# Slot numbers scattered in two parts around the second half of the first gathers, and dense steps dealt evenly over the first layer

## The chip, the cores and the metric

The kernel runs on one core of one Trainium2 chip. The metric is the device time of one execution in microseconds (us). Engines are named as in the profile: PE (TensorE matmul), PEld (TensorE weight load), DVE (VectorE), ACT (ScalarE), POOL (GpSimd), SP (SyncE, which only issues transfers here).

## The reference

`x` has 50,000 nodes with 128 features. There are 12,500 edges `src -> dst`, sorted by `dst`, each with one of 8 types. The result is two residual blocks, each followed by a layer norm over the features:

```python
x = _layernorm(x + _L0_gnn_ref(x, ...))      # embedding, then two relational layers
x = _layernorm(x + _L1_gnn_ref(x, ...))      # one relational layer with means by type, then attention over the edges
```

Each relational layer is, for all nodes, a dense product with a 128x128 matrix (`self_loop` or `root`), and, for the edges, a message `h[src] @ W[etype]` scaled by an edge coefficient and summed over the edges with the same `dst`. The first two layers have `W[r] = sum_b w_coe[r, b] * bases[b]` with 4 bases. The last part scores each edge, takes a softmax over the edges of a node (and the node itself), and sums the weighted rows. A node without incoming edges only needs the dense products and the norms.

## The kernel before, in words

**Two kinds of work.** The *dense* work takes all 50,000 nodes as if none had an edge, in blocks of 384 rows: load, transpose, three products, two norms, store. It is cut into 137 dense steps (`DENSE_STEPS`), software pipelined: one dense step moves several blocks by one stage each, on SP, PE, ACT and DVE (the functions `dense(k)` of these engines). The *edge* work takes the 12,500 edges, padded to 98 tiles of 128, in 25 groups of four tiles (the last has two), through three layers of messages and the attention. Only nodes with incoming edges have their rows replaced at the end, by a scatter into `out` (L612).

**Edge layers.** A step `(l, s)` of layer `l` does the transposes of group `s+1` (PE L711 for source rows, L724 for node rows), the products of group `s` (PE L735 and L753, four bases of coefficients times source rows, which DVE L1270 has multiplied in `CBM`, 128x2048), the segment sums (DVE L1313), the rows of the group (PE L767) and the transposes back of group `s-1` (PE L778). Layer 0 reads rows of `x` that POOL gathers by `src` into `G` and by the first edge of each node into `XD`. Its results go to the table `h_d`, by slot (the place of the node among the edges), and layer 1 gathers from `h_d` by `slot_i`. Layer 2 gathers from `y_d`, the attention from `l_d`, with the same slots.

**Slots.** `sm_d` in memory maps a node to its slot. It is filled with a number out of bounds, then POOL scatters `iota_i` into it at `lead_i` (L570, 98 indirect transfers, one for each tile), and later looks up `slot_i` at `src_i` (L582, another 98). A look-up needs every scatter to have landed.

**The order on POOL**, written out by hand: the gathers of groups 0 to 11 of layer 0 (for each group four of `G`, four of `XD`); the 98 scatters; a wait until all have landed (L574); a wait for `relation_done` (L576), as the gathers from group 12 on write into parts of `G` and `XD` that hold the indices, weights and intermediate results of the preparation; the gathers of groups 12 to 24 (100 transfers); the look-ups of the first `EARLY = 3` groups (12 transfers); a wait until all of `h_d` is stored; then, for each group of layer 1, its gather from `h_d` and after it the look-ups of group `g + EARLY`:

```python
            for g in range(NG[1]):
                g_.wait_ge(slots_found[g % EARLY], sum(GRP[1][j][1] for j in range(g % EARLY, g + 1, EARLY)) * 16)
                gather("h", g, h_d, slot_i, g3, slot_bound)
                if EARLY + g < NG[1]:
                    look_up(EARLY + g)
```

**Dense steps and their places.** `DENSE` (L270) gives how many dense steps stand in each step of a layer, and `schedule()` (L249) writes the list `ITEMS`, which PE, ACT, DVE and SP all follow. Before, layer 0 has 3 or 4 in each step up to step 11 (45 dense steps) and 1 or 2 from step 12 on (19); "between" layers 0 and 1 stand 2, layer 1 has 37, layer 2 has none, and the 32 that are left stand beside the scores of the attention.

**The relation matrices** of layer 2 are made in an item of their own, "relations", ahead of step 5 of layer 0: PE transposes them (L795), ACT copies them (L1015), PE multiplies them (L801), ACT copies the products into `V[2]` (L1018). `V[2]` holds until then the coefficients of layer 1, which DVE has worked out in steps 0 to 3 (L1419) and which SP stores at the same item (L495). ACT waits for the landing of that store (L1012) before any of its copies. It ends the item by writing zeros over 6144 columns of `XD` (L1019), where the weights lay.

Of the kernel before, what the change touches and what calls it, by code (L numbers as in the profile page):

```python
# [6 lines left out]
def gnn_program(nc, x, src, dst, etype, W_emb, b_emb, bases, w_coe, self_loop, bn_gamma, bn_beta,  # L7
# [6 lines left out]
    f32, bf16, i32, u8 = mybir.dt.float32, mybir.dt.bfloat16, mybir.dt.int32, mybir.dt.uint8  # L14
    ALU, ACT, AX = mybir.AluOpType, mybir.ActivationFunctionType, mybir.AxisListType

    P = 128
    N, D = x.shape
    E = src.shape[0]
    R = comp.shape[0]  # L20
# [4 lines left out]
    T = -(-E // P)  # L25
# [13 lines left out]
    HALF = 15  # L39


    NT = N // P
# [16 lines left out]
    with ctx:  # L59
# [19 lines left out]
        sm_d = dram("sm_d", (N, 1), i32)  # L79
# [4 lines left out]
        def places(buf, rows, widths):  # L84
            o, a = 0, []
            for w in widths:
                a.append(buf[0:rows, o:o + w])
                o += w
            assert o <= buf.shape[1], (o, buf.shape)
            return a  # L90

        G = sb("G", [P, T * D])
        g3 = G[:, :].rearrange("p (t f) -> p t f", f=D)
        XD = sb("XD", [P, T * D])
# [15 lines left out]
        ident = sb("ident", [P, P])  # L110
# [17 lines left out]
        lead_i = sb("lead_i", [P, T], i32)  # L128
        slot_i = sb("slot_i", [P, T], i32)
# [45 lines left out]
        IP = P // PART  # L175
        LATE = 4 * (HALF - 3)
        RELW, BT_cols = XD[:, LATE * D:(LATE + 2 * R) * D], XD[:, (LATE + 2 * R) * D:(LATE + 2 * R + IP) * D]
# [3 lines left out]
        OHU, nrm_late = OHU_f[0:T, :].bitcast(u8), nrmL_f[0:T, :]  # L181
        SR, CT, CB = SR_f[0:PART * R, :], CT_f[0:PART * NB, :], CB_f[0:PART * R, :]
        LATE_END = LATE + 2 * R + IP
        ei_f, big_f, iota_f, ef_f = places(G[:, 4 * (HALF - 3) * D:4 * HALF * D], P, [4 * P, NT, T, 4 * P])
        ei, big_i, iota_i = ei_f[0:T, :].bitcast(i32), big_f.bitcast(i32), iota_f.bitcast(i32)
        FU, TU = TYP[0][0:T, 0:P], TYP[1][0:T, 0:P]
        ef = ef_f[0:T, :]

# [9 lines left out]
        BK = [ctx.enter_context(nc.psum_tensor(f"BK{k}", [P, 512], f32)) for k in range(8)]  # L198


        EARLY = 3

# [12 lines left out]
        slots_set, slots_found = sem("slots_set"), [sem(f"slots_found{k}") for k in range(EARLY)]  # L217
# [49 lines left out]
                items.append(("scores", 3, g, rest[k[0]:k[1]]))  # L267
            return items

        DENSE = {0: lambda s: 3 + int(s % 2 == 0) if s < 12 else 1 + int(s % 3 == 0), "relations": 0, "between": (0, 2, 2), 1: lambda s: 1 + int(s % 3 == 0), 2: lambda s: 0}  # L270
        ITEMS = schedule()

        def first_products(s):
# [81 lines left out]
        def _(sp):  # L355
# [77 lines left out]
            def before(l, s):  # L433
                if l == 2:
                    for g in ((0, 1) if s == -1 else (s + 2,)):
                        if g < NG[l]:
                            load_types(g)
                if s + 1 >= NG[l]:
                    if l < 2:
                        next_coefficients(l, s)  # L440
                    return
                n, t0, w, c = group(l, s + 1)
                k = (s + 1) % 2
                if l == 0:
                    if s == 0:
                        sp.wait_ge(parts_taken, 9)
                        sp.dma_start(wr_d, SR).then_inc(parts_stored, 16)
                        sp.wait_ge(score_columns, 1)
                    if s == 1:
                        sp.wait_ge(parts_stored, 16)  # L450
                        for j in range(PART):
                            sp.dma_start(cut(Wr[j * IP:(j + 1) * IP, :], D), wr_d[j * R:(j + 1) * R, :].rearrange("r (i o) -> i r o", o=D)
                                         ).then_inc(parts_moved, 16)
                    if s >= 1:
                        sp.wait_ge(products_made, n - 1)
                    sp.dma_start(CR[k][:, 0:c], ch_d[:, t0 * P:t0 * P + c]).then_inc(bias_rows[k], 16)
                    next_coefficients(l, s)
                    landed(sp, "x", s + 1)
                    sp.dma_start(xs_d[t0 * P:t0 * P + c, :].rearrange("(t p) f -> p t f", p=P),
                                 g3[:, t0:t0 + w, :]).then_inc(x_kept[(s + 1) % 4], 16)  # L460
                if l == 1:
                    sp.wait_ge(products_made, n - 1)
                    if s == -1:
                        sp.wait_ge(nodesT_stored, NG[0] * 16)
                        sp.wait_ge(table_stored, NG[0] * 16)
                        for j in range(4):
                            sp.wait_ge(x_kept[j], uses(j, 4, NG[0]) * 16)
                    sp.dma_start(XDT[n % 2][:, 0:c], hT_d[:, t0 * P:t0 * P + c]).then_inc(nodesT_loaded[k], 16)
                    next_coefficients(l, s)
                    if s >= 1:  # L470
                        sp.wait_ge(rows_taken, n - 1)
                    sp.dma_start(cut(XS[k][:, 0:c], D), xs_d[t0 * P:t0 * P + c, :].rearrange("(t p) f -> p t f", p=P)
                                 ).then_inc(x_back[k], 16)
# [16 lines left out]
                                 xd3[:, t0:t0 + w, :]).then_inc(y_stored, 16)  # L490

            for kind, l, s, steps in ITEMS:
                if kind == "relations":
                    sp.wait_ge(coefs1_ready, 1)
                    sp.dma_start(cb_d[1].rearrange("b (t e) -> t b e", e=P), cut(TM, P)).then_inc(coefs1_stored, 16)  # L495
                if kind == "step":
                    before(l, s)
                if kind == "step" and l == 0:
                    after(l, s)
                for k in steps:  # L500
                    dense(k)
                if kind == "step" and l:
                    after(l, s)
# [10 lines left out]
        def _(g_):  # L514
# [46 lines left out]
            def first_gathers(g):  # L561
                gather("x", g, x, src_i, g3, node_bound)
                gather("node", g, x, lead_i, xd3, node_bound)
# [2 lines left out]
            for g in range(HALF - 3):  # L566
                first_gathers(g)
            g_.wait_ge(table_filled, 32)
            for t in range(T):
                g_.indirect_dma_start(  # L570
                    out=sm_d, out_offset=bass.IndirectOffsetOnAxis(ap=lead_i[:, t:t + 1], axis=0),
                    in_=iota_i[:, t:t + 1], in_offset=None,
                    bounds_check=node_bound, oob_is_err=False).then_inc(slots_set, 16)
            g_.wait_ge(slots_set, T * 16)  # L574
            g_.wait_ge(flags_stored, 32)
            g_.wait_ge(relation_done, 3)  # L576
            for g in range(HALF - 3, NG[0]):
                first_gathers(g)

            def look_up(g):  # L580
                for t in range(GRP[1][g][0], sum(GRP[1][g])):
# [301 lines left out]
        def _(act):  # L883
# [62 lines left out]
            for q in range(8):  # L946
                act.wait_ge(bases_combined, q + 2)
                nc.scalar.copy(SR[:, q * 512:(q + 1) * 512], BK[(0, 7)[q % 2]][0:PART * R, :]).then_inc(parts_taken, 1)
            act.wait_ge(dense_weights, 7)
            act.wait_ge(coefs_stored, (3 + 8) * 16)  # L950

# [57 lines left out]

            for kind, l, s, steps in ITEMS:  # L1010
                if kind == "relations":
                    act.wait_ge(coefs1_stored, 16)  # L1012
                    act.wait_ge(weight_products, 4)
                    for k in range(2):
                        nc.scalar.copy(WrT[:, k * 4 * D:(k + 1) * 4 * D], BK[k][:, :]).then_inc(act_weights, 1)  # L1015
                    act.wait_ge(weight_products, 5)
                    for k in range(2):
                        nc.scalar.copy(V[2][:, k * 4 * D:(k + 1) * 4 * D], BK[2 + k][:, :]).then_inc(relation_done, 1)  # L1018
                    nc.scalar.activation(XD[:, LATE * D:LATE_END * D], ident[:, 0:1].broadcast_to([P, (LATE_END - LATE) * D]),  # L1019
                                         ACT.Copy, scale=0.0).then_inc(relation_done, 1)  # L1020
                if kind == "step":
                    if s + 1 < NG[l]:
                        transposed(l, s + 1)
                    if l == 1 and 0 <= s - 1 <= NG[1]:
                        deviation(s - 1)
                    if l == 0 and 0 <= s < NG[0]:
                        take_rows(l, s)
                    if l == 0 and 0 <= s - 1 < NG[0]:
                        take_back(l, s - 1)
                    if l == 0 and 0 <= s < NG[0]:  # L1030
                        nodes(l, s)
                for i, k in enumerate(steps or [None]):
                    if k is not None:
                        dense(k)
                    if i == 0 and kind == "step" and l and 0 <= s < NG[l]:
                        nodes(l, s)
                if kind == "step":
                    if l == 2 and 0 <= s - 1 < NG[l]:
                        take_back(l, s - 1)
                    if l == 1 and 0 <= s - 1 <= NG[1]:  # L1040
                        normalize(s - 1)
# [523 lines left out]
```

## Time and profile before

| | |
|---|---|
| Median of 3 runs | 1425.29 us (1419.4 to 1425.37) |
| Profiled execution, its own time | 1424.22 us |
| Its span in the trace | 1422.5 us |
| PE busy | 1177.3 us, 83% |
| DVE busy | 985.1 us, 69% |
| POOL busy | 882.4 us, 62% |
| ACT busy | 723.4 us, 51% |

All starts below are counted from the start of the span; 1.7 us of the execution's time lie outside of it. "Busy" of POOL is the time in which it issues an indirect transfer, that is, writes its descriptors; the gap of 0.30 us between two of them is counted as idle with the releaser "issue". A row of the timeline has start, duration, engine, line, operation, what it writes and reads, the number merged, and in brackets the idle time before it and what ended that.

### The profile page before, as it was taken

Reading aid. Unit: us, or ns where it says so; the run is one execution under the profiler, and the core shown is the slowest. Engines: PE = TensorE matmul, PEld = TensorE weight load, DVE = VectorE, ACT = ScalarE, POOL = GpSimd, SP = SyncE. Lnnn points to the kernel's source line nnn. Section 1 sums busy time; section 2 is a strip of 40 time slices with the busy share of each in tenths; the row PEclk is TensorE's granted clock in tenths of the full one; section 3 lists DMA queues with packets and bytes.
Section 4 is the critical chain, followed back from the end, with each engine's and each line's share of the span. In section 5 each row is a group of like instructions: output and inputs, shape, how many; then the busy total and the mean of one; then the engine's idle time right before and its main releaser. Section 6 shows DMA issues by size and latency. Waiting matters only on the chain.

```text
span 1422.5 us, 20348 instructions
## 1 busy us (share of the span) xinstructions
PE 1177.3 (83%) x5820; PEld 784.8 (55%) x5820; DVE 985.1 (69%) x2628; ACT 723.4 (51%) x1977; POOL 882.4 (62%) x811
## 2 busy tenths in 40 slices
PE   0499789979999879999999799999999788339760
PEld 0266556647666646655556555555556566238650
DVE  6877545646565549998889676666665688679760
ACT  0257667747665737777778812222223578414330
POOL 6777777777778377777770177760000777407775
PEclk9889999989999989999999889999999799559995
DMA  6377747767887646777765312221211233103311
GB/s 156 83 247 231 177 108 155 178 165 219 252 252 217 187 129 196 213 214 214 214 197 187 113 46 60 68 66 50 51 50 52 70 109 110 57 22 94 100 64 34
DMA packets 192228, 192.46 MB, mean 135 GB/s; under 512 B 30489, under 2 KB 153279, under 8 KB 191878
## 3 DMA queue, kind: packets, MB, share of 16 engines
q1 hardware_dynamic: 163406, 168.20, 40.7%
q0 software_dynamic: 25184, 21.18, 6.0%
q10 hardware_dynamic: 3528, 1.77, 0.5%
q8 instruction: 49, 0.80, 0.2%
q14 instruction: 61, 0.50, 0.1%
HBM read 142.58 MB, written 66.19 MB: 147 GB/s over the span
## 4 chain that ended last, share of the span: by engine, by line
POOL 43%; PE 32%; issue 15%; DVE 5%; ACT 3%; DMA 2%; POOLq 0%; DVEq 0%; ACTq 0%
POOL G L556 18%; PE BK L745 12%; POOL sm_d L570 7%; POOL out L612 7%; POOL slot_i L582 6%; PE BK L753 4%; POOL XD L556 4%; PE BK L767 3%; PE BK L735 3%; PE BK L724 1%; PE BK L783 1%; PE BK L711 1%; PE BK L778 1%; PE BK L671 1%; PE BK L694 1%
## 5 line engine op out<-in xcount | busy, mean ns | idle before, releaser
L556 POOL DMA_INDIRECT G<-l_d,slot_i x98 | 101.7, 1038 | 176.5 <-issue 176.5
L753 PE MATMUL BK<-CBM,V 128*128 128x512 f32 (+1 forms) x400 | 182.0, 598 | 0.0
L745 PE MATMUL BK<-CBM,V 128*128 128x512 f32 (+1 forms) x400 | 173.3, 586 | 0.0
L556 POOL DMA_INDIRECT G<-y_d,slot_i x98 | 114.3, 1167 | 90.1 <-issue 90.1
L1270 DVE TENSOR_TENSOR CBM<-CBM,EW 128x2048 f32<-128x2048 f32 (+1 forms) x50 | 112.6, 2251 | 79.1 <-ACT EW L955 78.1
L1313 DVE TENSOR_TENSOR_SCAN EW<-FLG,EW,BK 128x512 f32<-128x512 uint8 x96 | 120.5, 1255 | 52.9 <-PE BK L753 26.9
L612 POOL DMA_INDIRECT out<-CBM,lead_i x98 | 99.0, 1010 | 81.7 <-ACT CBM L1059 52.1
L671 PEld LDWEIGHTS BK<-KC,pT 128*128 128x128 f32 x782 | 108.4, 201 | 74.4 <-issue 64.7
L671 PE MATMUL BK<-KC,pT 128*128 128x129 f32 x782 | 118.0, 289 | 30.3 <-DVE Z L1247 30.2
L1289 DVE SCALAR_TENSOR_TENSOR CBM<-TYP,EW 128x512 f32<-128x512 uint8 (+1 forms) x200 | 122.9, 676 | 28.4 <-PE BK L745 27.6
L556 POOL DMA_INDIRECT G<-in_x,src_i x98 | 117.4, 1197 | 32.3 <-issue 29.6
L556 POOL DMA_INDIRECT G<-h_d,slot_i x98 | 106.5, 1086 | 48.9 <-issue 48.9
L582 POOL DMA_INDIRECT slot_i<-sm_d,src_i x98 | 117.3, 1197 | 29.9 <-issue 29.9
L745 PEld LDWEIGHTS BK<-CBM,V 128*128 128x128 f32 x400 | 76.6, 191 | 93.4 <-issue 75.9
L931 ACT ACTIVATE Z<-Z,small 128x128 f32<-128x128 f32 x391 | 127.3, 392 | 0.0
L556 POOL DMA_INDIRECT XD<-in_x,lead_i x98 | 108.7, 1110 | 29.9 <-issue 29.9
L570 POOL DMA_INDIRECT sm_d<-G,lead_i x98 | 107.3, 1095 | 29.9 <-issue 29.9
L753 PEld LDWEIGHTS BK<-CBM,V 128*128 128x128 f32 x400 | 75.5, 194 | 89.4 <-issue 88.9
L966 ACT ACTIVATE EW<-EW,b2c 128x512 f32<-128x512 f32 (+1 forms) x25 | 17.8, 713 | 208.6 <-DVE EW L1313 208.6
L1247 DVE SCALAR_TENSOR_TENSOR Z<-BK,small,bcB 128x128 f32<-128x128 f32 x391 | 113.2, 345 | 8.5 <-DMA out<-Z 3.7
L694 PE MATMUL BK<-xT,M 128*128 128x384 f32 (+1 forms) x262 | 112.1, 511 | 0.3
L700 PE MATMUL BK<-hT,M 128*128 128x384 f32 (+1 forms) x262 | 111.2, 508 | 0.0
(315 smaller groups left out, 2564.6 us busy)
## 6 DMA issues: line engine op xcount, KB each, us to landing
CBM<-cb_d SPq DMA_DIRECT2D x48, 1024.0 KB, 7.2
XB<-in_x SPq DMA_DIRECT2D x130, 192.0 KB
out<-Z SPq DMA_DIRECT2D x130, 192.0 KB, 2.0
xs_d<-G SPq DMA_DIRECT2D x24, 256.0 KB, 7.0
hT_d<-EW SPq DMA_DIRECT2D x24, 256.0 KB
h_d<-EW SPq DMA_DIRECT2D x24, 256.0 KB
EW<-hT_d SPq DMA_DIRECT2D x24, 256.0 KB, 4.3
EW<-xs_d SPq DMA_DIRECT2D x24, 256.0 KB, 7.6
```

What stands on the lines that cost most here:

```text
L556: g_.indirect_dma_start(out=to[:, t, :], out_offset=None, in_=table, in_offset=bass.IndirectOffsetOnAxis(ap=idx[:, t:t + 1], axis=0), boun ...
L570: g_.indirect_dma_start(out=sm_d, out_offset=bass.IndirectOffsetOnAxis(ap=lead_i[:, t:t + 1], axis=0), in_=iota_i[:, t:t + 1], in_offset=None,
L582: g_.indirect_dma_start(out=slot_i[:, t:t + 1], out_offset=None, in_=sm_d, in_offset=bass.IndirectOffsetOnAxis(ap=src_i[:, t:t + 1], axis= ...
L612: g_.indirect_dma_start(out=out, out_offset=bass.IndirectOffsetOnAxis(ap=lead_i[:, t0 + t:t0 + t + 1], axis=0), in_=OT[g % 4][:, t * D:(t ...
L671: nc.tensor.matmul(bank[:, t * (D + 1):(t + 1) * (D + 1)], pT[q % 3][:, t * D:(t + 1) * D], KC[:, :], start=True, stop=True)
L694: nc.tensor.matmul(BK[5][:, 0:n * D], M[0][:, :], xT[q % 3][:, 0:n * D], start=True, stop=True).then_inc(h1_made, 1)
L745: last = nc.tensor.matmul(u, V[2][:, r * D:(r + 1) * D], TYPED[q % 3][:, r % B * 512:r % B * 512 + c], start=False, stop=(r == R - 1))
L753: last = nc.tensor.matmul(u, V[l][:, b * D:(b + 1) * D], cb[:, b, :], start=False, stop=(b == B - 1))
L931: last = nc.scalar.activation(o, o, ACT.Copy, scale=rs2[q % 2][:, t:t + 1])
L1247: last = nc.vector.scalar_tensor_tensor(out=Z[y][:, t * D:(t + 1) * D], in0=norm_bank(q)[:, t * (D + 1):t * (D + 1) + D], scalar=rs1[q % 2 ...
L1289: nc.vector.scalar_tensor_tensor(out=TYPED[q % 3][:, r % B * 512:r % B * 512 + c], in0=TYP[g % 2][:, 0:c], scalar=float(r), in1=HM[:, 0:c] ...
L1313: nc.vector.tensor_tensor_scan(SUM[n % 2][:, 0:c], FLG[:, t0 * P:t0 * P + c], source, first, ALU.mult, ALU.add).then_inc(sums_ready, 1)
```

## The change

The 98 scatters of slot numbers are split: 49 stand where all stood, and 49 behind the gathers of groups 12 to 24, followed by the wait for their landing. The look-ups of six groups rather than three stand ahead of layer 1. The numbers that are scattered are kept in `slot_i` itself until it is overwritten by the look-ups, as their old place is overwritten by a gather of the second half. Dense steps of layer 0 are dealt 2 or 3 to each step (63 in all, 64 before), and 4 stand between layers 0 and 1 (2 before), so that 31 are left for the scores. SP stores the coefficients of layer 1 in step 4, and ACT waits for that store only ahead of its copies into `V[2]`. The zeros are written in two parts: 4096 columns in the preparation, 2048 at the relations.

```diff
@@ -181,8 +181,9 @@
-        ei_f, big_f, iota_f, ef_f = places(G[:, 4 * (HALF - 3) * D:4 * HALF * D], P, [4 * P, NT, T, 4 * P])
-        ei, big_i, iota_i = ei_f[0:T, :].bitcast(i32), big_f.bitcast(i32), iota_f.bitcast(i32)
+        ei_f, big_f, ef_f = places(G[:, 4 * (HALF - 3) * D:4 * HALF * D], P, [4 * P, NT, 4 * P])
+
+        ei, big_i, iota_i = ei_f[0:T, :].bitcast(i32), big_f.bitcast(i32), slot_i
@@ -198,7 +199,7 @@
-        EARLY = 3
+        EARLY = 6
@@ -267,7 +268,7 @@
-        DENSE = {0: lambda s: 3 + int(s % 2 == 0) if s < 12 else 1 + int(s % 3 == 0), "relations": 0, "between": (0, 2, 2), 1: lambda s: 1 + int(s % 3 == 0), 2: lambda s: 0}
+        DENSE = {0: lambda s: 2 + int(s % 3 == 0), "relations": 0, "between": (0, 4, 2), 1: lambda s: 1 + int(s % 3 == 0), 2: lambda s: 0}
@@ -490,11 +491,11 @@
             for kind, l, s, steps in ITEMS:
-                if kind == "relations":
+                if kind == "step":
+                    before(l, s)
+                if kind == "step" and (l, s) == (0, 4):
                     sp.wait_ge(coefs1_ready, 1)
                     sp.dma_start(cb_d[1].rearrange("b (t e) -> t b e", e=P), cut(TM, P)).then_inc(coefs1_stored, 16)
-                if kind == "step":
-                    before(l, s)
@@ -566,16 +567,21 @@
             g_.wait_ge(table_filled, 32)
-            for t in range(T):
-                g_.indirect_dma_start(
-                    out=sm_d, out_offset=bass.IndirectOffsetOnAxis(ap=lead_i[:, t:t + 1], axis=0),
-                    in_=iota_i[:, t:t + 1], in_offset=None,
-                    bounds_check=node_bound, oob_is_err=False).then_inc(slots_set, 16)
-            g_.wait_ge(slots_set, T * 16)
+
+            def enter_slots(tiles):
+                for t in tiles:
+                    g_.indirect_dma_start(
+                        out=sm_d, out_offset=bass.IndirectOffsetOnAxis(ap=lead_i[:, t:t + 1], axis=0),
+                        in_=iota_i[:, t:t + 1], in_offset=None,
+                        bounds_check=node_bound, oob_is_err=False).then_inc(slots_set, 16)
+
+            enter_slots(range(T // 2))
             g_.wait_ge(flags_stored, 32)
             g_.wait_ge(relation_done, 3)
             for g in range(HALF - 3, NG[0]):
                 first_gathers(g)
+            enter_slots(range(T // 2, T))
+            g_.wait_ge(slots_set, T * 16)
@@ -946,6 +952,7 @@
                 nc.scalar.copy(SR[:, q * 512:(q + 1) * 512], BK[(0, 7)[q % 2]][0:PART * R, :]).then_inc(parts_taken, 1)
+            nc.scalar.activation(BT_cols, ident[:, 0:1].broadcast_to([P, IP * D]), ACT.Copy, scale=0.0)
             act.wait_ge(dense_weights, 7)
@@ -1009,15 +1016,14 @@
                 if kind == "relations":
-                    act.wait_ge(coefs1_stored, 16)
                     act.wait_ge(weight_products, 4)
                     for k in range(2):
                         nc.scalar.copy(WrT[:, k * 4 * D:(k + 1) * 4 * D], BK[k][:, :]).then_inc(act_weights, 1)
                     act.wait_ge(weight_products, 5)
+                    act.wait_ge(coefs1_stored, 16)
                     for k in range(2):
                         nc.scalar.copy(V[2][:, k * 4 * D:(k + 1) * 4 * D], BK[2 + k][:, :]).then_inc(relation_done, 1)
-                    nc.scalar.activation(XD[:, LATE * D:LATE_END * D], ident[:, 0:1].broadcast_to([P, (LATE_END - LATE) * D]),
-                                         ACT.Copy, scale=0.0).then_inc(relation_done, 1)
+                    nc.scalar.activation(RELW, ident[:, 0:1].broadcast_to([P, 2 * R * D]), ACT.Copy, scale=0.0).then_inc(relation_done, 1)
```

## Rows read from the trace of the kernel before

**Rows 1.** The chain that ended last, in order of time, at the ends of POOL's stretch

```profile
471.14 11.33 issue
...
706.04 7.15 DMA G<-h_d,slot_i
```

**Rows 2.** Groups of POOL's instructions, 159.44 to 464.3 us

```profile
L570 POOL DMA_INDIRECT sm_d<-G,lead_i x98 | 107.3, 1095 | 29.9 <-issue 29.9
L556 POOL DMA_INDIRECT G<-in_x,src_i x50 | 61.5, 1231 | 17.6 <-issue 14.9 <-DMA sm_d<-G,lead_i 2.7
L556 POOL DMA_INDIRECT XD<-in_x,lead_i x50 | 55.2, 1104 | 15.2 <-issue 15.2
L582 POOL DMA_INDIRECT slot_i<-sm_d,src_i x12 | 14.7, 1226 | 3.7 <-issue 3.7
```

**Rows 3.** POOL's timeline, ends of its stretches

```profile
159.44 1.04 POOL L570 DMA_INDIRECT sm_d<-G,lead_i  x1 [0.30 <-issue]
...
298.96 1.04 POOL L556 DMA_INDIRECT G<-in_x,src_i  x1 [2.69 <-DMA sm_d<-G,lead_i]
...
463.23 0.99 POOL L582 DMA_INDIRECT slot_i<-sm_d,src_i  x1 [0.30 <-issue]
482.47 1.00 POOL L556 DMA_INDIRECT G<-h_d,slot_i  x1 [18.25 <-issue]
484.90 1.00 POOL L556 DMA_INDIRECT G<-h_d,slot_i  x1 [1.43 <-issue]
```

**Rows 4.** Timelines of DVE and POOL, issues that met a DVE product

```profile
593.04 2.29 DVE L1270 TENSOR_TENSOR CBM<-CBM,EW 128x2048 f32<-128x2048 f32 x1 [1.11 <-ACT EW L955]
...
594.28 1.92 POOL L582 DMA_INDIRECT slot_i<-sm_d,src_i  x1 [0.30 <-issue]
...
425.56 3.12 POOL L556 DMA_INDIRECT XD<-in_x,lead_i  x1 [0.30 <-issue]
...
430.29 1.24 POOL L556 DMA_INDIRECT G<-in_x,src_i  x1 [0.30 <-issue]
```

**Rows 5.** Line L1270, its instructions from 159 to 464 us

```profile
L1270 DVE TENSOR_TENSOR CBM<-CBM,EW x19: 1226/2293/2350, 191.3 to 459.5; 128x2048 f32<-128x2048 f32 x18, 128x1024 f32<-128x1024 f32 x1
```

**Rows 6.** Timelines of PE and ACT around the relations

```profile
180.62 3.78 PE L801 MATMUL BK<-gw,XD 128*128 128x128 f32 x16 [12.57 <-ACT XD L1015]
185.56 0.66 PE L711 MATMUL BK<-ident,G 128*128 128x128 f32 x4 [1.16 <-ACT V L1018]
...
179.49 1.07 ACT L1015 COPY XD<-BK 128x512 f32<-128x512 f32 x2 [8.54 <-DMA cb_d<-V]
```

**Rows 7.** PE's timeline, group 12 and later steps of layer 0

```profile
305.54 1.11 PE L711 MATMUL BK<-ident,G 128*128 128x128 f32 x4 [4.27 <-DMA G<-in_x,src_i]
312.38 1.12 PE L724 MATMUL BK<-ident,XD 128*128 128x128 f32 x4 [5.72 <-DMA XD<-in_x,lead_i]
...
354.45 0.60 PE L711 MATMUL BK<-ident,G 128*128 128x128 f32 x4
364.89 0.60 PE L711 MATMUL BK<-ident,G 128*128 128x128 f32 x4
378.24 0.60 PE L711 MATMUL BK<-ident,G 128*128 128x128 f32 x4
...
476.81 0.38 PE L778 MATMUL BK<-ident,EW 128*128 128x128 f32 x2
```

**Rows 8.** PE's timeline in layer 1, groups 19 and 20

```profile
713.23 0.98 PE L711 MATMUL BK<-ident,G 128*128 128x128 f32 x4 [2.17 <-DMA G<-h_d,slot_i]
714.00 1.92 PE L735 MATMUL BK<-EW,M 128*128 128x512 f32 x2
...
727.94 0.60 PE L711 MATMUL BK<-ident,G 128*128 128x128 f32 x4
728.38 1.02 PE L735 MATMUL BK<-EW,M 128*128 128x512 f32 x2
```

**Rows 9.** Who PE waited for, 575 to 714 us

```profile
PE BK L711 <- DMA G<-h_d,slot_i: 8.4, 5, 2.2
```

## The prediction

> **What bounds the kernel now.** I read the chain in order of time first, as the change touches the first 480 us and the claim to test is which engine holds them. Up to layer 1 the chain runs through POOL and PE in turn; then comes a piece of 11.33 us in which nothing is held up but the landing of the last rows of `h_d`, and from the first gather of layer 1 on it is POOL, issue after issue, up to a landing at 706 us [rows 1]. So two dates matter: when the gathers of layer 1 can begin (482.47 now), and how late the gather of group 19 lands, which is the last one that PE waits for.
>
> POOL's timeline shows one stretch without a pause from 159.44 (first scatter) to 464.22 (end of the last look-up ahead of layer 1); then POOL is idle for 18.25 us until `h_d` is complete [rows 3]. In that stretch stand 98 scatters, 100 gathers and 12 look-ups, all at about the same price [rows 2]. That is the whole room on POOL: the new order puts 12 more look-ups into it.
>
> PE has much more room. It stands still for 12.57 us at the relations, where ACT had waited for the landing of a store [rows 6], and for 4.27 and 5.72 us at group 12, whose gathers stand behind all the scatters [rows 7].
>
> **The price of an issue on POOL.** An undisturbed one takes 1.00 us and a gap of 0.30 [rows 3]. The busy time of the stretch is 107.3 + 61.5 + 55.2 + 14.7 = 238.7 us for 210 issues, thus 28.7 us more than 1.00 each [rows 2]. The long ones explain it: an issue that begins while DVE is in its product of 2048 columns ends 0.87 us after that product does (594.28 + 1.92 = 596.20 against 593.04 + 2.29 = 595.33), 0.92 us late [rows 4]. There are 19 such products in the stretch [rows 5], so one costs POOL 28.7 / 19 = 1.5 us. The two ends for one are 0.92 us (that row) and 2.4 us (the row of 3.12, 2.12 late, with the one of 1.24 behind it in the same step) [rows 4].
>
> This decides what 12 more look-ups cost. Taken by their own mean, 1.226 us plus the gap of 0.31, they are 18.4 us [rows 2]. Taken by the issue and the number of products, they are 12 x 1.30 = 15.6 us, since all 19 products fall inside the stretch in either order (group 6 to group 24) and there is no twentieth. I take 15.6. The Trainium skill, SBUF — State Buffer, section "Who interferes with whom", has the rule behind it: a DVE instruction with two inputs in SBUF excludes a GpSimd instruction that reads SBUF for its whole duration, and the other way round. By that rule the number of products counts and the result is the 15.6; by the mean it would be the 18.4. The trace agrees as to the blocking of POOL, and shows no delay of the product.
>
> **The change part by part.**
>
> *Scatters split, gathers in between.* The same 98 scatters and 100 gathers in another order on the same queue: nothing for POOL's total. The wait for landings (2.69 us, 2.4 more than a gap [rows 3]) moves from in front of gather 12 to in front of the look-ups: nothing again. Gather 12 is issued from about 159.4 + 49 x 1.30 + 5 products at 1.5 = 230.6 on instead of 298.96 [rows 3].
>
> *PE in layer 0.* One dense step is 378.24 - 364.89 - (364.89 - 354.45) = 2.91 us of PE, a step of the edge work without any 10.44 - 2.91 = 7.53 us [rows 7]. One dense step fewer in the layer: -2.9 us. The relations: of PE's 12.57 us without work, ACT's wait of 8.54 us goes [rows 6], the rest (ACT finishing its dense work, copies, products) stays: -8.5 us. Group 12: ahead of the relations now stand 14 dense steps in place of 21, so step 5 begins at 185.6 - 7 x 2.91 - 8.5 = 156.7 instead of 185.56 [rows 6]. Steps 5 to 10 hold 14 dense steps: 6 x 7.53 + 14 x 2.91 = 85.9, and PE comes to group 12 at 242.6. Its node rows land 312.38 - 298.96 = 13.4 us after the first issue [rows 3, 7], at 244: of the waits of 4.27 and 5.72 us about 1.4 stay, -8.6 us. Later groups come every 10.4 us plus one product from POOL, 11.9, and PE needs 7.53 + 7/3 x 2.91 = 14.3. Together -20 us; the last transposes back move from 476.81 to about 457 [rows 7], and with them the release of the first gather from `h_d`, 5.7 us later (482.47 - 476.81), to about 463.
>
> *POOL at that time.* It ends the stretch at 464.2 + 15.6 = 479.8. So `h_d` now waits for POOL and not the other way round: the first gather of layer 1 begins at 479.8 instead of 482.47, -2.6 us. All of PE's gain except for this stands still behind POOL. The four dense steps "between" (12 us, from about 457) lie in PE's wait; what hides them is the 23 us until 480. If that cover were gone they would cost the two added ones, 5.8 us. The rest of the price of an early PE is that it waits longer.
>
> *Twelve look-ups fewer inside layer 1.* Group g is followed by the look-ups of g + 6 as long as there are any. Ahead of the gather of group 19 stood those of groups 3 to 21, 76 issues; now stand groups 6 to 24, 74 issues (group 24 has two tiles). So the twelve come out behind the last gather that PE waited for, except for two: -2.6 us for group 19. There PE waited 2.17 us, and after it ran the same transposes and products slower (0.98 against 0.60, 1.92 against 1.02 [rows 8]), which shows the lower of its two clock levels after the pause. With no pause there: -2.2 us and about -1.3 us. From group 20 on PE waits no more for a gather.
>
> *The store of coefficients in step 4.* The DMA passes behind SP's transfers of step 4; DVE has finished the coefficients at the start of step 3, so SP does not wait, and nobody behind it does. 0.
>
> *Zeros in two parts.* 4096 columns move into a time in which ACT waits for PE, 2048 remain. They release the second half of the gathers; in the old order and in the new one POOL comes there more than 50 us later. 0. Scores with 31 dense steps rather than 32: POOL's 98 gathers set that stage; 0.
>
> **Sum.** -2.6 - 2.2 - 1.3 = -6.1 us. Against the profiled execution, 1424.22 - 6.1 = 1418.1; against the median, which is 1.07 us above it, 1419.2. I take 1419. A difference of 0.5%, 7.1 us, is about what can be told from none.
>
> **The rivals.**
>
> *A. POOL holds the start of layer 1* (as above), 1419, own range 1413 to 1425 by 19 products at 1.5 +- 0.2 us and the pause at 484.90 (1.43 us [rows 3]), which may stay or go.
>
> *B. The collisions get cheap.* If each product cost POOL only the 0.92 of the row, the stretch would be 19 x 0.6 = 11 us shorter, the sum -17: 1408. For: the issues and PE's steps have a new rhythm, and the time an issue loses depends on where it meets the product. Against: in 19 products with four rhythms of steps the mean was 1.5. Near it lies the case that look-ups taken out of layer 1 pay in full (another -13.0 us, 1406); against it is the count of 76 and 74.
>
> *C. PE is the bound after all.* If POOL were not in the way, the start of layer 1 would come with PE, at 463, 19.5 us earlier: with the 3.5 us of group 19, 1402. Against: POOL would have to do 222 issues in 301 us, 1.36 each, with nearly no collisions.
>
> *D. Slower: collisions get dear.* The place is POOL's queue between the first scatter and the first gather of layer 1, the price up to 2.4 us for each of 19 products [rows 4]: with 2 or 3 dense steps in every step the product could always meet an issue that has just begun. That is 19 x 0.9 = +17 us on the stretch; with the -6.1 of the rest, +11: 1436. The start of layer 1 is later than before from a mean of 1.64 us on, the time longer from 1.82 on, and by what can be told from 2.2 on. For: the two long rows. Against: the mean of 19.
>
> A slow restart of PE after a longer pause is no case of its own: PE waited 8.4 us in all for gathers of layer 1 between 575 and 714 us [rows 9], and whatever it is late by up to that is taken out of those waits.
>
> **How the numbers follow.** A 0.77, B 0.10, C 0.04, D 0.09. Of A some 0.26 lies beyond -7.1 us and 0.51 within. Faster by over 0.5%: 0.26 + 0.10 + 0.04 = 0.40; within: 0.51 and a little of D, 0.53; slower 0.07. The range, 1407 to 1430, leaves out C, half of B and most of D beside the tails of A.
>
> **What the profile would show.** Right: the first gather of layer 1 at 478 to 482, with POOL's idle before it 1 us or less; PE idle for 20 to 35 us ahead of group 0; PE's wait at the relations down to 3 to 5 us; no wait or nearly none at group 12 (from about 243 us); no wait of PE at group 19; the busy time of POOL from the first scatter to the last look-up near 251 us. Wrong: POOL idle ahead of layer 1, an `h` gather before 475 or after 486, or a gain that arises behind 820 us, where nothing is changed.

## The result, and the profile after

The median fell from 1422.73 us (12 runs, 1419.4 to 1425.79) to 1416.32 us (12 runs, 1412.11 to 1419.79): a ratio of 0.9953 with a 95% interval of 0.994 to 0.9966, thus -6.4 us, just within the 0.5% that the prediction called no change. The profiled executions are 1424.22 and 1416.34 us, 7.9 us apart, as the one of before lies 1.5 us above its median. The kernel before was timed again beside each of the series of experiments below, and its medians there lie between 1420.0 and 1422.9 us. So a difference of medians from two series is uncertain by 2 to 3 us, and the ratios are the better measure.

POOL's timeline of the changed kernel, from the last scatter to the first gather of layer 1 (to be read against [rows 3]):

```profile
161.54 1.04 POOL L573 DMA_INDIRECT sm_d<-slot_i,lead_i  x1 [0.31 <-issue]
...
230.58 1.04 POOL L557 DMA_INDIRECT G<-in_x,src_i  x1 [0.30 <-issue]
...
443.11 1.04 POOL L588 DMA_INDIRECT slot_i<-sm_d,src_i  x1 [1.94 <-DMA sm_d<-slot_i,lead_i]
...
474.38 1.00 POOL L557 DMA_INDIRECT G<-h_d,slot_i  x1 [0.30 <-issue]
475.68 1.00 POOL L557 DMA_INDIRECT G<-h_d,slot_i  x1 [0.30 <-issue]
```

POOL goes from the last look-up to the first gather of layer 1 after 0.30 us; before, it was idle for 18.25. The gather begins 8.1 us earlier than before. SP's timeline shows that the rows it reads had long been there: the last store of `h_d` is issued at 456.18 (first row; second row, the kernel before), and such a store had landed 2.65 us later in the kernel before (482.47 - 479.82).

```profile
456.18 0.45 SPq L485 DMA_DIRECT2D h_d<-EW  x1
...
479.82 0.45 SPq L484 DMA_DIRECT2D h_d<-EW  x1
```

The groups of POOL's instructions in that stretch, to be read against [rows 2]:

```profile
L573 POOL DMA_INDIRECT sm_d<-slot_i,lead_i x98 | 107.8, 1100 | 29.9 <-issue 29.9
L557 POOL DMA_INDIRECT G<-in_x,src_i x50 | 57.5, 1150 | 15.2 <-issue 15.2
L557 POOL DMA_INDIRECT XD<-in_x,lead_i x50 | 54.3, 1087 | 15.2 <-issue 15.2
L588 POOL DMA_INDIRECT slot_i<-sm_d,src_i x24 | 24.0, 998 | 9.0 <-issue 7.0 <-DMA sm_d<-slot_i,lead_i 1.9
```

All 24 look-ups cost 0.998 us each: the last DVE product of the layer starts at 430.1, ahead of them. PE's timeline (to be read against [rows 6 to 8]) shows, in this order, the relations, a wait for a block of `x`, group 12 of layer 0, and groups 0, 7, 16, 19 and 20 of layer 1:

```profile
151.23 2.05 PE L807 MATMUL BK<-gw,XD 128*128 128x128 f32 x16 [2.50 <-ACT XD L1021]
...
193.04 0.90 PE L691 MATMUL BK<-ident,XB 128*128 128x128 f32 x3 [10.44 <-DMA XB<-in_x]
...
255.34 0.60 PE L717 MATMUL BK<-ident,G 128*128 128x128 f32 x4
...
481.56 0.69 PE L717 MATMUL BK<-ident,G 128*128 128x128 f32 x2 [8.36 <-DMA G<-h_d,slot_i]
...
569.16 1.12 PE L717 MATMUL BK<-ident,G 128*128 128x128 f32 x4 [4.40 <-DMA G<-h_d,slot_i]
...
673.02 0.66 PE L717 MATMUL BK<-ident,G 128*128 128x128 f32 x4 [1.36 <-DMA G<-h_d,slot_i]
...
705.56 0.60 PE L717 MATMUL BK<-ident,G 128*128 128x128 f32 x4
...
719.60 0.60 PE L717 MATMUL BK<-ident,G 128*128 128x128 f32 x4
```

Groups 7 and 16 in the kernel before:

```profile
575.35 0.66 PE L711 MATMUL BK<-ident,G 128*128 128x128 f32 x4 [1.36 <-DMA G<-h_d,slot_i]
...
678.36 0.66 PE L711 MATMUL BK<-ident,G 128*128 128x128 f32 x4 [1.65 <-DMA G<-h_d,slot_i]
```

Read as dates against the kernel before: the first gather -8.1 us, group 7 -6.2, group 16 -5.3, group 20 (727.94 before) -8.3. So 2.8 us were given back up to group 16, where POOL's own gather is 3.1 us nearer to its old date than the first one was. Then 3.0 were won at group 19, for which PE no longer waits. From there to the end the gain stays, near enough: -7.9 in the spans.

### The profile page after: what moved, and what is told of

The parts are those of the page before. It is cut to its first block and busy times, and to the rows that moved or that the text cites. A ratio compares the mean times of both kernels' runs of the same rounds, so it can differ in the third digit from the quotient of the medians.

```text
span 1414.6 us, 20348 instructions
## 1 busy us (share of the span) xinstructions
PE 1172.4 (83%) x5820; PEld 781.9 (55%) x5820; DVE 985.1 (70%) x2628; ACT 723.2 (51%) x1978; POOL 877.4 (62%) x811
## 5 line engine op out<-in xcount | busy, mean ns | idle before, releaser
L557 POOL DMA_INDIRECT G<-in_x,src_i x98 | 113.8, 1161 | 29.9 <-issue 29.9
L573 POOL DMA_INDIRECT sm_d<-slot_i,lead_i x98 | 107.8, 1100 | 29.9 <-issue 29.9
```

Of the source, the lines that this page charges most:

```text
L557: g_.indirect_dma_start(out=to[:, t, :], out_offset=None, in_=table, in_offset=bass.IndirectOffsetOnAxis(ap=idx[:, t:t + 1], axis=0), boun ...
```

## The experiments

The theory: POOL's queue, with what DVE does to it, holds the start of layer 1; PE's gain in the first layer is real but lies behind it; the look-ups moved ahead are paid in full there and give back only the 3 us of group 19. The rivals: the deal or the store of coefficients is what counts; each look-up taken out of layer 1 pays.

**One part undone or alone.** Four kernels. `after_early3` is the changed kernel with one number:

```diff
-        EARLY = 6
+        EARLY = 3
```

> The changed kernel with the look-ups of three groups instead of six ahead of layer 1. Theory (POOL's queue holds the start of layer 1, and twelve of the look-ups placed there pay nothing back, as they only vanish behind the gather of group 19): POOL is free 12 x 1.30 = 15.6 us earlier, at 458.8 instead of 474.4, and the last rows of the first layer land at about 458.8 too, so the first gather of layer 1 begins at 458.8 to 460; PE begins group 0 at about 470 instead of 481.6, when its dense steps are done; group 19 is again the last for which PE waits, and costs the 3 us that the changed kernel gained there. Time 11 to 13 us below the changed kernel, about 1404. Rival (the early look-ups are what pays, as they make layer 1 lighter): equal to or slower than the changed kernel, up to 15.6 us slower.

Measured: 1405.72 us, ratio to the kernel before 0.989 (0.987 to 0.991). That is 10.6 us below the changed kernel by the medians, 9 by the two ratios. The first gather, and groups 19 and 20 on PE:

```profile
460.06 1.00 POOL L557 DMA_INDIRECT G<-h_d,slot_i  x1 [0.30 <-issue]
...
692.71 0.66 PE L717 MATMUL BK<-ident,G 128*128 128x128 f32 x4 [1.68 <-DMA G<-h_d,slot_i]
...
705.73 0.60 PE L717 MATMUL BK<-ident,G 128*128 128x128 f32 x4
```

The first gather comes 14.3 us earlier than in the changed kernel, group 20 still 13.9 (705.73 against 719.60), the end of the span 12.2. PE waits for group 19 again, but the transposes behind the wait are not slow this time (0.66 and not 0.98). So the twelve early look-ups cost the changed kernel 14.3 us of start; of the 3 us that I had expected back at group 19, the dates show 0.4 by group 20, and 2.1 by the end of the span. The rival falls.

`before_split` is the kernel before with the scatters in two parts (the edits of `iota_i` and of POOL's program in the diff above) and nothing else.

> The kernel before with nothing but the split of the scatters (49 ahead of the second half of the gathers, 49 behind; slot numbers kept in slot_i). Theory: PE's two waits of 4.27 and 5.72 us at group 12 go, with the slow restart behind them, so the rows of the first layer are stored 10 to 12 us earlier, at about 471; POOL still is free at about 464. First gather of layer 1 at 470 to 473 instead of 482.5, layer 1 as before: time 9 to 12 us below the kernel before, that is, more than the whole change gives. Rival (the gain comes from the even deal or the early store of coefficients): no difference.

Measured: 1405.0 us, ratio 0.9876 (0.9856 to 0.9895): -17.6 us, more than expected, and 11 us more than the whole change. PE at group 12, and the first gather:

```profile
297.93 0.60 PE L716 MATMUL BK<-ident,G 128*128 128x128 f32 x4
298.37 0.60 PE L729 MATMUL BK<-ident,XD 128*128 128x128 f32 x4
314.19 0.60 PE L716 MATMUL BK<-ident,G 128*128 128x128 f32 x4
```

```profile
465.99 0.99 POOL L556 DMA_INDIRECT G<-h_d,slot_i  x1 [4.73 <-issue]
```

Group 13 begins at 314.19 instead of 330.67. Of these 16.5 us, 10.0 are the two waits [rows 7], 2.5 the faster step behind them (15.8 us from L729 to the next L716, 18.3 before), and about 4 had been gained ahead of them. The expectation, 10 to 12 us, had allowed up to 2 for the second and nothing for the third. The pause of 1.43 us behind the first gather [rows 3] is gone too. POOL is idle for 4.73 us only, so the split alone brings both queues within 5 us of each other. It took the same time as `after_early3` beside it (1405.72), which has in addition the even deal, the early store of coefficients and the zeros in two parts: next to the split, these three together bring nothing that can be told. The zeros were not tried by themselves.

`before_coefs` moves only the store of coefficients and ACT's wait; `after_late_coefs` puts them back in the changed kernel:

```diff
-                if kind == "relations":
+                if kind == "step" and (l, s) == (0, 4):
                     sp.wait_ge(coefs1_ready, 1)
...
-                    act.wait_ge(coefs1_stored, 16)
                     act.wait_ge(weight_products, 4)
...
                     act.wait_ge(weight_products, 5)
+                    act.wait_ge(coefs1_stored, 16)
```

> The kernel before with nothing but the store of layer 1's coefficients moved to step 4 and ACT's wait moved behind its first two copies. Theory: PE waits 8.5 us less at the relations and 8.5 us more at group 12, whose gathers stand behind all scatters on POOL, so the first gather of layer 1 stays at 482 and the time is the same within 2 us. Rival (PE's time in the first layer counts): 8 us faster.

Measured: ratio 1.0002 (0.9985 to 1.0019). The time moved to group 12 as expected, whose first wait went from 4.27 to 13.68 us:

```profile
304.30 1.12 PE L711 MATMUL BK<-ident,G 128*128 128x128 f32 x4 [13.68 <-DMA G<-in_x,src_i]
```

> The changed kernel with the store of coefficients and ACT's wait put back. Theory: the first layer ends some 8.5 us later, its last rows land at about 467 instead of 459, POOL is free at 474 only, so nothing moves: the same within 2 us, and PE's wait for group 0 falls from 8.4 us to nothing or nearly. Rival: 8 us slower.

Measured: 1414.89 us, ratio 0.9948 (0.993 to 0.9966), the same as the changed kernel. The reason held less well than the number: the last store of `h_d` was expected some 8 us later and is issued at 457.03, only 0.9 us later, and PE's wait for group 0, expected to vanish, is 8.51 us. ACT's wait for the landing is 3.69 us there and not 8.54, and a wait of PE for a block of `x` is 5.83 instead of 10.44. So this part of the change is worth little in the new order even to PE, and nothing to the time; and as it hardly moved PE's dates, it doesn't test whether they count.

**The deal, the look-ups, the product.** `before_even` has only the new `DENSE`, `before_early6` only `EARLY = 6`.

> The kernel before with nothing but the even deal of dense steps (2 or 3 in each step of the first layer, 4 between the layers), all scatters still ahead of the gathers of group 12. Theory: PE comes to group 12 at about 251 us and stands still until its rows land at 305 to 312; behind it steps 12 to 24 hold 12 to 13 dense steps more at 2.91 us, which POOL no longer hides, so the first gather of layer 1 begins some 35 to 38 us later, at about 519; time 30 to 38 us above the kernel before. Rival (the deal is neutral, as the number of dense steps is the same): within 3 us.

Measured: 1457.05 us, ratio 1.0242 (1.0202 to 1.0282), +34 us. PE's timeline at group 12, and POOL's at layer 1:

```profile
302.46 1.11 PE L711 MATMUL BK<-ident,G 128*128 128x128 f32 x4 [44.85 <-DMA G<-in_x,src_i]
309.07 1.12 PE L724 MATMUL BK<-ident,XD 128*128 128x128 f32 x4 [5.50 <-DMA XD<-in_x,lead_i]
```

```profile
514.22 0.99 POOL L556 DMA_INDIRECT G<-h_d,slot_i  x1 [59.25 <-issue]
```

The old, uneven deal was what covered POOL's 98 scatters. The even deal needs the split; the split does not need the even deal.

> The kernel before with nothing but the look-ups of six groups ahead of layer 1. Theory: the twelve look-ups fill POOL's idle time of 18.25 us ahead of layer 1, so the first gather of layer 1 stays at about 482 to 482.5; the gather of group 19 has two issues fewer ahead of it and PE's wait of 2.17 us there goes, with the slow products behind it: 2 to 4 us faster. Rival (each look-up taken out of layer 1 counts): 15.6 us faster.

Measured: 1420.07 us, ratio 0.998 (0.996 to 0.9999), -2.8 us. The first gather begins at 480.51 after 2.95 us of idle, and PE does not wait for group 19. The look-ups fit into POOL's idle time. PE's dates gain 0.7 us up to group 16 (677.63) and 3.4 at group 20 (724.58), so that 2.6 come at group 19, against 3.0 in the whole change.

`before_split_coefs` joins the two edits that help PE, with the old deal and `EARLY = 3`.

> The kernel before with the split of the scatters and the early store of the coefficients, the deal of dense steps and the look-ups of three groups as before. Theory: PE now has 8.5 us more than with the split alone, so the last rows of the first layer are stored at about 457 instead of 466; POOL is free at 461.3 with the split alone, so the first gather of layer 1 moves from 466.0 to about 461 and no further. Time about 4.7 us below the split alone, 1400. Rival (PE's gain is lost at group 12 or counts in full): 1405, or 1396.5.

Measured: 1403.24 us, ratio 0.9852 (0.9821 to 0.9884): of 4.7 us expected against the split alone, 1.8 came by the medians and 3.4 by the ratios, with intervals that overlap, so it is not shown that anything came. The profiled execution took 1410.82 us and is not typical of its runs (1402.47 to 1404.02 but for it). In it POOL reached layer 1 at 467.58 without idle, the rows had been stored at 452.19, and PE waited 14.30 us for group 0: in that execution PE ran further ahead and the start did not follow (465.99 with the split alone). These runs don't tell more.

`after_smallprod` measures what DVE takes from POOL. It multiplies 4 of the 2048 columns and leaves the rest of the product out, so its result is not that of the reference:

```diff
-                nc.vector.tensor_tensor(cb, cb, bc_mid(XT[n % 2][:, 0:c], B), ALU.mult).then_inc(coefs_applied, 1)
+                nc.vector.tensor_tensor(cb[:, :, 0:1], cb[:, :, 0:1], bc_mid(XT[n % 2][:, 0:1], B), ALU.mult).then_inc(coefs_applied, 1)
```

> The changed kernel with the product of coefficients and source rows cut from 2048 columns to 4 in layers 0 and 1: the rest of the product is left out, so the messages are summed without coefficients. Theory (what an issue on POOL costs beyond 1.00 us is the time for which this DVE product shuts it out): the long issues vanish, the 222 issues between first scatter and first gather of layer 1 have a busy time of 220 to 224 us instead of 243.6, POOL is free 20 us earlier, at about 453, and the first gather of layer 1 then waits for the rows of the first layer, at 457 to 459; layer 1 is lighter on POOL too, so the time falls by 15 us or more. Rival (the long issues come from the transfers or the queue itself): busy time stays near 243 us and the first gather of layer 1 near 474.

Measured: 1373.52 us, ratio 0.964 (0.9604 to 0.9677). POOL's groups, from the second scatter on:

```profile
L573 POOL DMA_INDIRECT sm_d<-slot_i,lead_i x97 | 96.5, 995 | 29.6 <-issue 29.6
L557 POOL DMA_INDIRECT G<-in_x,src_i x50 | 50.6, 1012 | 15.2 <-issue 15.2
L557 POOL DMA_INDIRECT XD<-in_x,lead_i x50 | 49.8, 997 | 15.2 <-issue 15.2
L588 POOL DMA_INDIRECT slot_i<-sm_d,src_i x24 | 24.6, 1026 | 10.9 <-issue 7.0 <-DMA sm_d<-slot_i,lead_i 3.9
```

221 issues are busy for 221.5 us, as against 243.6 for 222. POOL is then idle for 13.78 us ahead of layer 1, which begins at 456.21: with the product gone, PE's dates count.

**The same product without its grip on POOL.** `after_psum` is the whole computation, with the second operand read from PSUM (the memory that PE writes its results to), where PE's transposes leave it, and PE held until that is done, ahead of its transposes, its rows and the relations:

```diff
-                nc.vector.tensor_tensor(cb, cb, bc_mid(XT[n % 2][:, 0:c], B), ALU.mult).then_inc(coefs_applied, 1)
+                nc.vector.tensor_tensor(cb, cb, bc_mid(BK[0][:, 0:c], B), ALU.mult).then_inc(coefs_applied, 1)
...
+                if n:
+                    pe.wait_ge(coefs_applied, min(n, FIRST[2]))
...
+                if l == 0:
+                    pe.wait_ge(coefs_applied, min(n + 2, NG[0]))
...
+                    pe.wait_ge(coefs_applied, s + 1)
```

> The changed kernel, whole computation, with the product of coefficients and source rows reading the transposed rows from the PSUM bank in which PE left them instead of ACT's copy in SBUF, and PE waiting for that product before it writes over the bank. Theory (this DVE product shuts out an issue on POOL because it has two inputs in SBUF, not because of its length): with one input in SBUF the long issues go although the product still takes about 2.3 us; POOL is free near 445, the first gather of layer 1 begins at 456 to 460 as the rows of the first layer land, and layer 1 runs at PE's pace; time 25 to 40 us below the changed kernel, if PE's added waits cost nothing. Rival (the length of a DVE product counts, whatever it reads): POOL's 222 issues keep 20 us and more beyond 1.00 each, first gather near 474, no gain, or a loss from PE's waits in every step.

Measured: 1386.4 us, ratio 0.9761 (0.9745 to 0.9776), 30 us below the changed kernel by the medians, 27 by the ratios. The line of the product, and POOL's groups from the third scatter on:

```profile
L1281 DVE TENSOR_TENSOR CBM<-CBM,BK x50: 1195/2287/2289, 75.4 to 740.3; 128x2048 f32<-128x2048 f32 x48, 128x1024 f32<-128x1024 f32 x2
```

```profile
L573 POOL DMA_INDIRECT sm_d<-slot_i,lead_i x96 | 96.3, 1003 | 29.2 <-issue 29.2
L557 POOL DMA_INDIRECT G<-in_x,src_i x50 | 50.4, 1009 | 15.2 <-issue 15.2
L557 POOL DMA_INDIRECT XD<-in_x,lead_i x50 | 50.3, 1005 | 15.2 <-issue 15.2
L588 POOL DMA_INDIRECT slot_i<-sm_d,src_i x24 | 24.4, 1017 | 10.0 <-issue 7.0 <-DMA sm_d<-slot_i,lead_i 3.0
```

```profile
458.04 0.99 POOL L557 DMA_INDIRECT G<-h_d,slot_i  x1 [13.78 <-issue]
```

The product is as long as before (2.287 us, [rows 5] has 2.293), and 220 issues are busy for 221.4 us. The issues did meet the products: from 80 to 700 us 78 of them begin inside of one, and none is late. It was the operand, not the duration. Of the gain, 16.3 us are there at the first gather, 27.6 at group 24 (735.11 against 762.66).

A few issues are late even here, such as this one:

```profile
180.13 0.67 DVE L1340 SCALAR_TENSOR_TENSOR EW<-FLG,EW 128x512 f32<-128x512 uint8 x1
...
180.47 1.19 POOL L573 DMA_INDIRECT sm_d<-slot_i,lead_i  x1 [0.30 <-issue]
```

From 162 us to the start of layer 1 there are ten, and each begins inside of L1340, the masking of the node rows (L1329 before), and ends 0.86 to 0.88 us after it. That instruction has both its inputs in SBUF. The scan of L1324 just ahead of it, 1.28 us long, has one in SBUF and one in PSUM, and none of the 39 issues that begin inside of it from 80 to 700 us is late.

> The same with the look-ups of three groups ahead of layer 1. Theory: POOL is free at about 430, long before the rows of the first layer land, so that the first gather begins where it does with six groups, 456 to 460; in layer 1 POOL needs 10.4 us for a group and PE 11.0, so the look-ups cost nothing there: the same time as with six, within 3 us. Rival (POOL still bounds layer 1): 3 to 6 us slower than with six, or 10 us faster if POOL still held the start.

Measured: 1385.5 us, ratio 0.9759 (0.9738 to 0.9781), no different from six groups. POOL is idle for 27.20 us ahead of layer 1, and PE waits for no gather in it. Once POOL has time, where the look-ups stand does not matter.

## Why the prediction was right or wrong

**POOL holds the start of layer 1, not PE: shown.** In the new order POOL stands still for only 0.30 us ahead of the first gather, the last store of its rows had been issued 18.2 us before, and PE waits 8.36 us for group 0. The edit that takes twelve issues from POOL brings 9 to 10.6 us. In the old order `before_coefs`, which gives PE 9 us at the relations, leaves the time alone, as PE loses them at group 12.

**Twelve look-ups, priced by issue and number of products: shown.** They cost 24.0 / 24 + 0.30 = 1.30 us each, and the date moved by 14.3 us when they were taken away (15.6 expected). What I set beside it, the Trainium skill, SBUF — State Buffer, section "Who interferes with whom", says more than I used: a DVE instruction with at most one input in SBUF, outside its two-port modes, does not contend with GpSimd. `after_psum` agrees, with 1.4 us over 220 issues against 21.6 over 222.

**The step that failed is the price of a product to POOL.** I took 1.5 us for each of 19, and a busy time of POOL near 251 us. Measured are 243.6, thus 243.6 - 222 = 21.6 us for 18 products, 1.2 each. The 28.7 us of the kernel before were misread: not all of them belong to the product. Ten late issues of that stretch, 430.29 in [rows 4] among them, meet another DVE instruction, the masking of L1329:

```profile
429.98 0.67 DVE L1329 SCALAR_TENSOR_TENSOR EW<-FLG,EW 128x512 f32<-128x512 uint8 x1
```

They are 2.7 us late together, and in the new order no issue from 161 us on is late by that line. Of the other 4.4 us between 28.7 and 21.6, 1.7 are the product of group 6. It had moved ahead of the first scatter, as PE reached step 5 at 154, and cost 1.93 us there (157.01, 2.93 long), so that the stretch begins 2.1 us late. Another 0.9 are the last product, of half the width, which no issue now begins in. The rest is mostly that an issue and a product meet a little later: 1.37 us late on the mean of 17, 1.46 before. So the first gather came at 474.4 and not at 479.8, outside of the 478 to 482 that I gave as right and just past the 475 that I called wrong. Rival B, cheap collisions, was half the truth.

**The sum came out near (-6.1 forecast, -6.4 measured) by luck, as two terms were off in opposite ways.** I let layer 1 keep its pace on POOL. It lost 2.8 us between the first gather and group 16. With the start at -8.1 and that loss, -5.3 is what reached group 16, where I had -2.6. With the 3.0 of group 19 the two traces are 8.3 us apart, and 7.9 at the end; the medians are nearer to the forecast than the traces are. The 1419 was forecast from 1425.29, the median of three runs; that of twelve is 2.6 us lower, and so is the result. Issues of layer 1 grew dearer: its gathers take 1.092 us each on the mean and its look-ups 1.240 (474 to 680 us), against 1.057 and 1.208 in the kernel before (482 to 680 us). Why was not tried apart. What lies above 1.00 is the product's, as `after_psum` shows with 0.996 and 0.997.

**Group 19: mechanism right, size 3.0 for 3.5.** `before_early6` shows it alone, with 2.6. `after_early3` has the wait again, 1.68 us, but there it costs the dates only 0.8 us (14.7 us ahead of the changed kernel at group 16, 13.9 at group 20).

**PE in the first layer.** Right were the relations (2.50 + 1.16 us of waiting), the missing wait at group 12 and, nearly, the end: last transposes back at 452.85 for 457. But the way there was not as told. PE came to group 12 at 255.34 and not at 243, above all as it waited 10.44 us at 193.04 for a block of `x`, which the prediction held at nothing; the 457 was not worked out from the 243 but from the sum of the gains, so that this end is in part luck. Wrong was the idle time ahead of group 0, given as 20 to 35 us: it is 8.36. Between the last transposes and group 0 PE has six dense steps, two of the last step and the four "between", which took 20 us (453.06 to 473.2), and the prediction did not take them out of the pause. And of the piece of 11.33 us in [rows 1] only the last 2.65 are a landing: PE begins the last transposes at 476.81, and SP issues the store at 479.82.

**The rival on the slower side** did not come about; no product between the first scatter and the first gather of layer 1 cost more than 1.8 us in the new order. And what I did not weigh at all: that the split alone could be worth more than the whole. The numbers for it were there, 18.25 us of idle POOL and 10 us of waits at group 12, and the look-ups spend that idle time: with the other parts in place they cost 9 to 10.6 us.

## What to carry to other kernels

When two queues meet at a date, cost an edit on the one that is late there, and ask of every moved instruction who waits for the last thing it is taken away from: work taken out behind the last wait pays nothing. Try the parts of a change alone: here one part was worth 17.6 us, and the whole 6.4. When instructions of one engine come in two lengths, look for what runs on the other engine at the long ones, before counting them as its own price, and do it for each of the long ones: here they met two different lines.

## What the runs showed of the hardware

An indirect transfer costs POOL 0.98 to 1.00 us of issue and a gap of 0.30 whatever it moves in these kernels (rows of 512 bytes or numbers of 4), with 1.9 to 3.9 us for the last of 98 scatters to land. A DVE product of 2048 columns with both inputs in SBUF makes the issue that begins in it end 0.87 us after itself, 0.9 to 2.1 us late. The masking, 0.67 us long and with both inputs in SBUF, does the same and makes it 0.2 to 0.5 us late. With one input in PSUM the product takes the same 2.29 us and makes no issue late. Of the whole time this was the larger lever: 27 to 30 us in the changed kernel. In the orders with an even deal PE waits for a block of `x` at about 190 us for 3.6 to 10.4 us; what delays that transfer was not tried.
